# The node stage of a four-layer graph kernel with its chunk steps spread over 16 turns

## What was changed

A chunk's steps stand in more turns (12 turns ahead and 5 behind, in place of 8 and 1), so that what a step needs comes from an earlier turn. Most buffers get four or eight copies in place of two or four. Eight turns make a loop body. Each engine does its steps in another order: VectorE takes all statistics and then does both normalisations, ScalarE begins a turn with the gate's sigmoid, TensorE ends it with the second matmul, GpSimd begins it with gamma and beta. The four matmul banks are given out in another order. The computation is the same.

```diff
 class Turns:
...
-    U = 4
+    U = 8
...
 
 def node_turns(eng, n, ahead, behind, turn):
     U = Turns.U
-    start = 2 * U
+    start = U
     count = (n - 1 - ahead - start) // U
     end = start + U * count
     for i in range(-ahead, start):
...
-    AHEAD_N, BEHIND_N = 8, 1
+    AHEAD_N, BEHIND_N = 12, 5
     run = lambda eng, turn: node_turns(eng, n, AHEAD_N, BEHIND_N, turn)
...
+    def reached(eng, name, c):
+
+        if c is not None:
+            after(eng, name, c)
...
     def bank(t, use):
 
         return g.bank4[(5 * t.e + use) % 4]
-    Z2, X1TP, Z1P, XTP, Z1TP = range(5)
+    XTP, X1TP, Z1TP, Z2, Z1P = range(5)
...
     def stats_turn(t, d):
 
-        if t.number is not None and not -4 <= t.number + d < n:
+        if t.number is not None and not -7 <= t.number + d < n + 3:
...
     def after_turn(eng, name, t):
-        eng.wait_ge(s(name), t.times(1, 5))
+        eng.wait_ge(s(name), t.times(1, 8))
...
             def turn(t):
-                store("x3", X3, 2, g.x3_dram, "x3", t.at(-1))
-                store("x2", X2, 2, g.x2_dram[0:N, :], "x2", t.at(0))
-                store("x1", Y, 4, g.x1_dram[0:N, :], "x1", t.at(3))
-                c = t.at(8)
+                c = t.at(12)
                 if c is not None:
-                    freed(sp, "y", c, 4)
+                    freed(sp, "y", c, 8)
                     sp.sem_inc(s("turn_sp"), 1)
-                    sp.dma_start(X[c.slot(4)], rows(g.args["x"], c)).then_inc(s(f"load{c.slot(4)}"), 16)
-                store("z1", Z1, 2, g.z1_dram[0:N, :], "z1", t.at(4))
+                    sp.dma_start(X[c.slot(8)], rows(g.args["x"], c)).then_inc(s(f"load{c.slot(8)}"), 16)
+                store("z1", Z1, 4, g.z1_dram[0:N, :], "z1", t.at(7))
+                store("x3", X3, 4, g.x3_dram, "x3", t.at(-5))
+                store("x2", X2, 4, g.x2_dram[0:N, :], "x2", t.at(-3))
+                store("x1", Y, 8, g.x1_dram[0:N, :], "x1", t.at(5))
...
-                for name, c in (("x2", t.at(-2)), ("x3", t.at(-3))):
-                    if c is not None:
-                        after(pool, name, c)
+                reached(pool, "x2", t.at(-4))
+                reached(pool, "x3", t.at(-6))
...
             def turn(t):
-                shifts(t)
-                scatter(t, 0)
                 c = t.at(0)
                 if c is not None:
-                    after(pool, "x2", c)
-                    freed(pool, "x3", c, 2)
-                    stored(pool, "x3", c, 2)
-                    POOL.tensor_tensor(X3[c.slot(2)], X2[c.slot(2)], spread(g.gat_bias[2]), ALU.add).then_inc(s("x3p"), 1)
-                c = t.at(1)
-                if c is not None:
-                    v = VV[c.slot(4)]
+                    v = VV[c.slot(8)]
                     after(pool, "vn", c)
                     POOL.tensor_tensor(v, v, spread(g.gamma), ALU.mult).then_inc(s("vg"), 1)
                     after(pool, "vg", c)
                     POOL.tensor_tensor(v, v, spread(g.beta), ALU.add).then_inc(s("vb"), 1)
+                shifts(t)
+                scatter(t, 0)
+                c = t.at(-3)
+                if c is not None:
+                    after(pool, "x2", c)
+                    freed(pool, "x3", c, 4)
+                    stored(pool, "x3", c, 4)
+                    POOL.tensor_tensor(X3[c.slot(4)], X2[c.slot(4)], spread(g.gat_bias[2]), ALU.add).then_inc(s("x3p"), 1)
                 scatter(t, 1)
...
             def turn(t):
...
+                c = t.at(10)
                 if c is not None:
...
+                    pe.wait_ge(s(f"load{c.slot(8)}"), c.round(8, 16) + 16)
+                    reached(pe, "x1T", t.at(4))
+                    transposes(bank(t, XTP), X[c.slot(8)]).then_inc(s("xTp"), 1)
+                c = t.at(5)
                 if c is not None:
                     after(pe, "x1", c)
...
+                    reached(pe, "z1T", t.at(8))
+                    transposes(bank(t, X1TP), Y[c.slot(8)]).then_inc(s("x1Tp"), 1)
+                c = t.at(9)
                 if c is not None:
                     after(pe, "xT", c)
...
+                    reached(pe, "y", t.at(7))
                     A.matmul(flat(bank(t, Z1TP)), g.root1[:], flat(XT[c.slot(2)]), start=True, stop=True).then_inc(s("z1Tp"), 1)
...
+                c = t.at(4)
                 if c is not None:
                     after(pe, "x1T", c)
                     freed(pe, "v", c, 2)
...
+                c = t.at(8)
+                if c is not None:
+                    after(pe, "z1T", c)
+                    reached(pe, "z1", t.at(7))
+                    out = bank(t, Z2)
+                    for j in range(G4):
+                        A.matmul(out[:, j, :], g.ones3[:], g.b2_parts[:], start=True, stop=False)
+                        ins = A.matmul(out[:, j, :], Z1T[c.slot(2)][:, j, :], g.root2[:], start=False, stop=True)
+                    ins.then_inc(s("z2p"), 1)
+                    reached(pe, "xT", t.at(10))
+                    transposes(bank(t, Z1P), Z1T[c.slot(2)]).then_inc(s("z1p"), 1)
             run(pe, turn)
...
         def _(act):
             def turn(t):
+                c = t.at(3)
+                if c is not None:
+                    gc = G[c.slot(4)]
+                    after(act, "Lp", c)
+                    freed(act, "v2", c, 4)
+                    ACTE.activation(gc, gate_view(c)[:, :, D:2 * D], ACT.Exp, scale=-1.0).then_inc(s("g1"), 1)
+                    after(act, "g1", c)
+                    ACTE.activation(gc, gc, ACT.Ln, bias=g.ones[:, 0:1]).then_inc(s("g2"), 1)
+                    after(act, "g2", c)
+                    ACTE.activation(gc, gc, ACT.Exp, scale=-1.0).then_inc(s("g"), 1)
                 w = stats_turn(t, -1)
                 if w is not None:
                     after_turn(act, "stats", w)
 
...
+                    reached(act, "x1", t.at(4))
+                    reached(act, "vn", t.at(-1))
                     ACTE.activation(g.ln4[:], g.st4[w.slot(2)][:, :, 2], ACT.Ln, bias=g.eps[:, 0:1], scale=1.0 / D).then_inc(s("ln"), 1)
...
+                c = t.at(10)
                 if c is not None:
...
+                    after(act, "xTp", c)
+                    freed(act, "z1Tp", c, 2)
+                    ACTE.activation(XT[c.slot(2)], bank(t, XTP), ACT.Copy).then_inc(s("xT"), 1)
+                c = t.at(5)
                 if c is not None:
                     after(act, "x1Tp", c)
                     freed(act, "Lp", c, 2)
                     ACTE.activation(X1T[c.slot(2)], bank(t, X1TP), ACT.Copy).then_inc(s("x1T"), 1)
...
+                c = t.at(9)
                 if c is not None:
                     after(act, "z1Tp", c)
                     freed(act, "z1p", c, 2)
                     freed(act, "z2p", c, 2)
                     ACTE.activation(flat(Z1T[c.slot(2)]), flat(bank(t, Z1TP)), ACT.Relu, bias=g.b1_col[:, 0:1]).then_inc(s("z1T"), 1)
...
+                c = t.at(-2)
                 if c is not None:
...
+                    after_turn(act, "nb", w)
+                    freed(act, "x3p", c, 4)
+                    stored(act, "x2", c, 4)
+                    for j in range(G4):
+                        ins = ACTE.activation(X2[c.slot(4)][:, j, :], VV[c.slot(8)][:, j, :], ACT.Identity,
+                                              bias=shift(w, TC, j), scale=rstd(w, TC, j))
+                    ins.then_inc(s("x2"), 1)
+                c = t.at(-4)
+                if c is not None:
+                    after_turn(act, "nb", w)
+                    for j in range(G4):
+                        ins = ACTE.activation(X3[c.slot(4)][:, j, :], X3[c.slot(4)][:, j, :], ACT.Identity,
+                                              bias=shift(w, TD, j), scale=rstd(w, TD, j))
+                    ins.then_inc(s("x3"), 1)
+                c = t.at(8)
+                if c is not None:
+                    after(act, "z1p", c)
+                    stored(act, "z1", c, 4)
+                    ACTE.activation(Z1[c.slot(4)], bank(t, Z1P), ACT.Copy).then_inc(s("z1"), 1)
...
             def turn(t):
-                c = t.at(3)
-                if c is not None:
-                    stored(dve, "x1", c, 4)
-                    freed(dve, "w", c, 4)
-                    freed(dve, "x1Tp", c, 4)
-                    normed(t, TA, M[c.slot(2)], Y[c.slot(4)], "x1")
-                c = t.at(1)
-                if c is not None:
-                    normed(t, TB, VV[c.slot(4)], VV[c.slot(4)], "vn")
-                c = t.at(4)
+                c = t.at(7)
                 if c is not None:
                     after(dve, "z2p", c)
-                    V.scalar_tensor_tensor(M[c.slot(2)], bank(t, Z2), 0.0, X[c.slot(4)], ALU.max, ALU.add).then_inc(s("y"), 1)
+
+                    z2 = g.bank4[(5 * (t.e - 1) + Z2) % 4]
+                    V.scalar_tensor_tensor(M[c.slot(4)], z2, 0.0, X[c.slot(8)], ALU.max, ALU.add).then_inc(s("y"), 1)
                 c = t.at(2)
                 if c is not None:
```

(100 more changed lines are left out.)

## The program it belongs to

```python
x = layernorm(x + rgcn(x, ...))      # relu(x @ root + b + edge part), twice
x = layernorm(x + gated(x, ...))     # relu(layernorm(gate * m + (1 - gate) * x) * gamma + beta)
x = layernorm(x + gat(x, ...))       # three attention layers and a bias
x = layernorm(x + gat_residual(x, ...))
```

## Where the time went without the edit

| what | value |
|---|---|
| median of 3 runs (lowest, highest) | 7365.03 us (7362.67, 7377.98) |
| the profiled execution's own time, and its span | 7358.18 us, 7356.5 us |
| first and last start of a statistics instruction (L1427) | 147.5 us, 1229.2 us |
| busy in the whole span: PE, DVE, ACT, POOL | 54%, 63%, 27%, 49% |

### Its profile

The page is one execution under the profiler, slowest core; times in us unless marked ns, Lnnn a source line. Parts: engine busy times, 40 slices in busy tenths (PEclk is TensorE's granted clock), DMA queues, the critical chain, the costliest instruction groups (busy, mean ns, idle before and its releaser), DMA issues. The chain is left out here.

```text
span 7356.5 us, 91075 instructions
## 1 busy us (share of the span) xinstructions
PE 3994.9 (54%) x14186; PEld 2455.6 (33%) x14186; DVE 4632.9 (63%) x15951; ACT 1991.2 (27%) x5060; POOL 3627.9 (49%) x4056
## 2 busy tenths in 40 slices
PE   2888886887877784078865120040034543333565
PEld 1455553333533353055543120030023432222344
DVE  5777776997379986278824842952876134444566
ACT  1777774111111111045521120030012210000577
POOL 0767676776643302722264136227356756666222
PEclk9988887998589955578855575585555555555555
DMA  4333332111410043122211032023034112222454
GB/s 185 121 121 127 117 124 75 25 25 53 135 59 25 22 126 103 50 65 68 67 49 31 24 76 45 0 88 51 5 122 145 48 35 32 32 32 32 123 157 149
DMA packets 319463, 546.04 MB, mean 74 GB/s; under 512 B 71167, under 2 KB 102575, under 8 KB 319370
## 3 DMA queue, kind: packets, MB, share of 16 engines
q1 hardware_dynamic: 215882, 404.56, 16.6%
q0 software_dynamic: 103488, 140.52, 9.9%
HBM read 262.27 MB, written 285.30 MB: 74 GB/s over the span
## 5 line engine op out<-in xcount | busy, mean ns | idle before, releaser
L1647 DVE SCALAR_TENSOR_TENSOR work<-psL,w_ring,work 128x128 f32<-128x128 f32 x2352 | 700.5, 340 | 0.0
L1550 POOL DMA_INDIRECT work<-x_dram,idx_ring x588 | 556.1, 946 | 208.8 <-issue 151.4
L1617 ACT ACTIVATE work<-psT 128x128 f32<-128x128 f32 x784 | 215.8, 277 | 1373.4 <-PE psT L1576 1373.4
L1589 PE MATMUL psL<-Wrel,work 128*128 128x512 f32 x784 | 435.4, 637 | 154.2 <-DVE work L1647 144.7
L947 DVE SCALAR_TENSOR_TENSOR work<-carry,in_first,sums_all 128x128 f32<-128x128 f32 x1176 | 430.1, 427 | 67.7 <-PE psT L702 47.5
L1576 PE MATMUL psT<-ident,work 128*128 128x128 f32 x784 | 298.4, 383 | 283.8 <-DMA work<-x_dram,idx_ring 189.1
L810 ACT ACTIVATE work<-psT 128x512 f32<-128x512 f32 x343 | 204.1, 595 | 912.2 <-PE psT L702 912.2
L1550 POOL DMA_INDIRECT work<-gat_dram,idx_ring x392 | 371.0, 946 | 139.3 <-issue 76.8
L1930 POOL DMA_INDIRECT U_dram<-work,add_row x196 | 311.2, 1588 | 230.9 <-DMA U_dram<-work,add_row 187.6
L1590 PE MATMUL psL<-Wrel,work 128*128 128x512 f32 x784 | 406.2, 600 | 0.0
L1853 DVE SCALAR_TENSOR_TENSOR sums_all<-sums_all,same_ring (+1 forms) x1176 | 378.5, 382 | 22.1 <-DVE same_ring L1843 10.0
(11 more groups left out here) (358 smaller groups left out, 11358.1 us busy)
## 6 DMA issues: line engine op xcount, KB each, us to landing
x_dram<-sums_all SPq DMA_DIRECT2D x294, 256.0 KB, 2.1
work<-x_dram SPq DMA_DIRECT2D x245, 256.0 KB, 2.9
gat_dram<-RW SPq DMA_DIRECT2D x147, 264.0 KB, 2.0
U_dram<-sums_all SPq DMA_DIRECT2D x1, 25872.0 KB
sums_all<-U_dram SPq DMA_DIRECT2D x98, 264.0 KB, 2.7
sums_all<-in_x SPq DMA_DIRECT2D x98, 256.0 KB, 3.0
z_dram<-sums_all SPq DMA_DIRECT2D x98, 256.0 KB, 3.0
x_dram<-work SPq DMA_DIRECT2D x98, 256.0 KB, 2.7
```

The lines of the kernel that those rows point to most:

```text
L1550: nc.gpsimd.indirect_dma_start(g.ring[j][:, 0:width], None, table, row_index).then_inc(s(f"row{j}"), 16)
L1589: A.matmul(out[:, 0:512], g.T2[j % 2], g.Wrel[layer][:, 0:512], start=True, stop=True)
L1647: ins = V.scalar_tensor_tensor(out, p, w, out, ALU.mult, ALU.add)
```

## Measured

New time over old: 1.0077, so slower.

The changed kernel took 7425.17 us (median of 4 runs, 7418.88 to 7428.36) against 7364.31 us of the kernel before: a ratio of 1.0077, with a 95% interval of 1.006 to 1.0095. It is slower by 61 us, and the time lies outside the predicted range.

What follows compares the result with a forecast made beforehand. The prediction took the fullest engine, TensorE at 9.1 us, to bound the node stage's turn. At 9.0 us a turn, 167 us saved less 27 us for extra turns took 140 us off 7365: 7225 us, range 7165 to 7300.

Steps and rivals of the forecast that it cites:

- A turn is set by a round trip: Node stage before the change: no engine full, 10.7 us a turn, VectorE waiting 2.4 us of it for ScalarE's 1/std.
- What remains is the fullest engine: Node stage after the change: TensorE at 9.1 us bounds the turn, VectorE right behind it at 8.4 us.
- 9.0 us a turn: Node stage turn after the change, loop's ends included, down from 10.7 us; gives back 98 x 1.7 = 167 us.
- The strongest way to the other side: Node stage: bank order or code outside the loop adds an equal wait; turn stays 10.7 us, 7405 us; slower had 0.07.
- 27 us for eight more turns to fill and drain: Node stage's ends: eight more partly filled turns for the longer pipeline, estimated at a third of a turn each, cost 27 us.
- TensorE's clock: Node stage: TensorE's 9.1 us a turn would be less if its granted clock rose from 0.90 because it idles less.

## Review

### Why the prediction was wrong

The prediction was 7225 us, and the kernel took 7425. The main cause is one GpSimd instruction, the addition of the last bias. The change put it behind gamma and beta, the shifts (two small instructions that use ScalarE's 1/std) and a scatter. In the same turn VectorE's statistics wait for it, while the next gamma waits for the normalisations that VectorE does after those statistics. That makes a round trip VectorE - GpSimd - VectorE of 11.0 us in each turn. With this one instruction moved to the head of GpSimd's turn, and nothing else, the kernel took 7289.57 us, 136 us less; moved behind a further scatter it took 7516.21 us, 91 us more. The rest of the change is worth its price: with the instruction at the head of the turn the ratio to the kernel before was 0.9891, with it right behind gamma and beta 0.9749.

- **"A turn is set by a round trip": right.** In the kernel before, VectorE waited 2.4 us a turn for ScalarE's 1/std. In the changed kernel its normalisations wait 0.0 us for it.
- **"What remains is the fullest engine": the step that failed.** It took the old wait to be gone, which was so, then the engines' busy times for what is left, 9.0 us a turn, and so put any new wait in each turn at nothing. The new order was not followed through GpSimd, whose steps the change also reordered. VectorE then waited 154.8 us in 53 turns for GpSimd, where it had waited 132.4 us in 56 for ScalarE, and the turn grew from 10.7 to 11.3 us. Over 98 turns the 2.3 us above the forecast turn are 225 us, and the kernel missed the forecast by 200. The kernel's text held all of it: the wait for the bias addition stands in VectorE's statistics of the same turn, the wait for the normalisation at the head of GpSimd's turn.
- **The strongest way to the other side, a new wait as long as the old one in each turn, came true in its effect,** at 7405 us by the prediction's sum; slower had a chance of 0.07. Its cause did not: it named the matmul banks and the code outside the loop, and it was GpSimd's order.
- **"9.0 us a turn" as the floor: about right, but for other engines,** once the round trip is gone and the addition is kept out of VectorE's way. With the addition first in GpSimd's turn the turn was 9.86 us with VectorE busy without a gap, because one normalisation a turn was held up beside GpSimd's addition (the eight took 3.69 us in place of 2.13). With the addition right behind gamma and beta, where it meets only statistics, the turn was 8.67 us and the kernel took 7194.16 us. TensorE, named as the fullest engine with 9.1 us, needed about 8.0 us of it at the full clock (92.7% of 8.67). VectorE filled the turn, and so did GpSimd, which the prediction had at 7.6 us of busy time: with the gaps ahead of its own scatters it needs the turn too, and it waited only 0.9 us in 600 for VectorE. Which of the two sets the turn of 8.67 us wasn't separated. That this kernel's 7194.16 us lies in the predicted range says nothing for the prediction, which was for another order of GpSimd.
- **27 us for eight more turns to fill and drain: about right, as far as an estimate tells.** With the addition right behind gamma and beta the statistics run from 150.5 to 1054.8 us, 904 us; less 98 turns of 8.67 us that leaves 54 us, where the kernel before, with 1082 us and 98 turns of 10.71 us, leaves 32 us. The difference is 22 us. It rests on the length of a single turn: 0.1 us more a turn would take 10 us off it.
- **TensorE's clock: not the main cause.** It was granted 0.81 to 0.82 of its full clock after the change, against 0.90 before. But turns at the full clock grew too: two turns of the kernel before, from 621.8 to 641.8 us, had a clock of 1.00 and took 20.0 us; in the changed kernel the turn from 613.7 to 624.7 us had 1.00 and took 11.0 us. And the clock followed the place of GpSimd's bias addition, with TensorE's work unchanged: from 400 to 1000 us it was 0.77 with the addition behind the second scatter, 0.82 in the changed kernel, 0.95 with it first and 0.97 with it right behind gamma and beta. Longer turns go with a low clock, and the round trip alone doesn't explain them: in the middle of the changed kernel 15 of 52 turns took 12.0 us or more (one of them 12.07 us at 0.56), the others 11.0 to 11.2.

Putting GpSimd's old order back alone, with all else changed, gave 7383.14 us: there the addition stands behind shifts that wait for ScalarE's 1/std (156.4 us in 51 turns), which ScalarE in its new order makes later in its turn. So neither the old nor the new order of GpSimd fitted the other engines' new order.

### What to carry to other kernels

When a software pipeline is reordered, follow every pair of engines through the new turn: an instruction that nobody waits for in its turn can stand at the end, and one that another engine wants in the same turn has to be done before that engine comes to it. Among the places that are early enough, what it runs beside decides: here the head of the turn was early enough, and the place behind gamma and beta was better. Busy times can be taken for the floor only when no chain goes out and comes back within a turn, and even then an engine's own gaps count. And a wait that disappears is worth what the next chain leaves of it: here the wait of 2.4 us went and one of 2.9 us came.

### What the runs showed of the hardware

GpSimd's 128x512 additions and some of VectorE's instructions hold each other up, the one until the other has ended. VectorE's addition of two 128x512 tiles takes 0.68 us when GpSimd isn't adding and 1.75 us when it starts during GpSimd's beta addition: with the bias addition behind gamma and beta, VectorE's starts at 619.43 us and ends at 621.19, and GpSimd's timeline beside it is

```profile
619.02 1.62 POOL L1292 TENSOR_TENSOR sums_all<-sums_all,beta 128x512 f32<-128x512 f32 x1
620.60 1.72 POOL L1298 TENSOR_TENSOR sums_all<-sums_all,gat_bias 128x512 f32<-128x512 f32 x1
```

The beta addition ends at 620.64, and VectorE's ends 0.55 us later, a little less than its own length. GpSimd's bias addition takes 1.72 us there in place of 1.28, so there it seems to be GpSimd that is held. With GpSimd's old order put back, beta met the normalisations and not this addition: the addition took 0.68 us in all 54 turns, and a normalisation of 128x128, usually 0.33 us, that started at 613.12 us, 0.07 us behind beta, took 1.28 us and ended 0.08 us behind beta's end. With the bias addition first in GpSimd's turn, single normalisations took up to 2.07 us beside it; these started some 0.5 us ahead of the addition, while the scatter before it still ran, and what held them in that half microsecond stays open. The statistics kept their 0.41 us beside the bias addition. The Trainium skill, in "SBUF — State Buffer", section "Who interferes with whom", says that VectorE with two inputs in SBUF, or in a mode that uses both its ports, shares a port pair with GpSimd, and that whichever issues first holds the pair for its whole instruction while the other is fully blocked. This trace agrees for the addition with two inputs, which ends 0.55 us behind GpSimd's.

The price of such a collision depends on where it falls. The same GpSimd addition cost VectorE 1.56 us a turn among the normalisations and nothing among the statistics, and between the two places lay 1.4% of the kernel's time (ratios of 0.9891 and 0.9749). An engine's busy time holds such waits: of VectorE's 8.67 us in the faster of the two, about 1.6 us, as an estimate, are its two additions held beside GpSimd's (1.76 and 1.16 us in place of 0.68 each).
